# Local attention: wider score streams and the mask on VectorE; global attention: low parts and division on VectorE, exponential with bias and sums on ScalarE

**Profiler page.** How to read it: one execution, slowest core, us unless ns; L and a number is a source line. 1 busy time by engine, 2 the same in 40 slices (tenths; PEclk the granted TensorE clock), 3 DMA queues, 4 the chain that set the end, 5 groups by cost and what they waited for, 6 DMA issues and landing times.

```text
span 152.1 us, 2464 instructions; the slowest of 8 cores (143.4 to 152.1 us)
## 1 busy us (share of the span) xinstructions
PE 131.8 (87%) x939; PEld 85.4 (56%) x939; DVE 94.8 (62%) x183; ACT 58.3 (38%) x106; POOL 61.4 (40%) x60
## 2 busy tenths in 40 slices
PE   4899979949999968994799798999999989849852
PEld 4778965635437734442567555656574857527730
DVE  0544996464293261318934989792929999897542
ACT  3275423320104127332516581644537286711210
POOL 5100052191036310519303699366676648630010
PEclk9999975895599999999569999999999999995985
DMA  4478986049899989799229704928400000000001
GB/s 121 115 248 214 292 254 274 15 134 381 224 269 334 312 257 375 280 332 420 97 82 424 327 0 164 373 45 355 172 0 0 0 0 4 2 0 0 0 0 69
DMA packets 6087, 26.49 MB, mean 174 GB/s; under 512 B 1499, under 2 KB 2651, under 8 KB 3132
## 3 DMA queue, kind: packets, MB, share of 16 engines
q1 hardware_dynamic: 5644, 25.84, 49.3%
q10 hardware_dynamic: 432, 0.50, 1.3%
HBM read 26.08 MB, written 0.26 MB: 173 GB/s over the span
## 4 chain that ended last, share of the span: by engine, by line
PE 60%; DMA 13%; DVE 10%; POOL 6%; issue 5%; ACT 3%; SPq 1%; DVEq 0%; ACTq 0%; POOLq 0%
PE products L960 14%; PE products L972 11%; DMA ring<-in_weights 9%; PE products L1155 7%; PE products L1071 5%; DMA ctx_rows<-in_ctx 4%; POOL qx L585 3%; PE products L1085 3%; PE products L1040 3%; PE products L938 2%; DVE wl L287 2%; POOL wl L287 2%; PE products L1098 2%; PE products L1118 2%; DVE qx L738 2%
## 5 line engine op out<-in xcount | busy, mean ns | idle before, releaser
L585 POOL TENSOR_TENSOR qx<-qx,tables 128x256 f32<-128x256 f32 x16 | 13.9, 890 | 23.9 <-ACT qx L468 23.9
L287 POOL TENSOR_TENSOR wl<-ring,wh 128x1024 fp32r<-128x1024 f32 x8 | 23.4, 2931 | 0.0
L972 PE MATMUL products<-ring,ctxT 128*128 128x512 f32 x32 | 20.9, 767 | 0.8 <-DMA ring<-in_weights 0.8
L287 DVE TENSOR_TENSOR wl<-ring,wh 128x1024 fp32r<-128x1024 f32 x12 | 21.1, 1784 | 0.0
L273 ACT ACTIVATE wh<-ring 128x1024 fp32r<-128x1024 f32 x20 | 20.8, 1053 | 0.0
L1155 PE MATMUL products<-ring,vT 128*128 128x512 f32 x32 | 14.8, 605 | 0.0
L729 DVE TENSOR_TENSOR qx<-qx,tables 128x512 f32<-128x512 f32 x8 | 8.7, 1086 | 6.5 <-ACT qx L468 6.5
L149 POOL TENSOR_TENSOR norm_rstd<-norm_moments,norm_power 128x1 f32<-128x1 f32 x4 | 2.7, 675 | 24.6 <-DVE norm_moments L141 24.6
L745 DVE TENSOR_TENSOR S<-products,cap 128x256 f32<-128x256 f32 x8 | 3.4, 425 | 13.0 <-PE products L1098 12.9
L590 POOL TENSOR_TENSOR S<-S,srec 128x256 f32<-128x256 f32 x8 | 7.4, 925 | 9.6 <-DVE srec L757 9.6
L972 PEld LDWEIGHTS products<-ring,ctxT 128*128 128x128 f32 x32 | 6.9, 243 | 7.2 <-issue 6.1
(11 more groups left out here) (153 smaller groups left out, 251.0 us busy)
## 6 DMA issues: line engine op xcount, KB each, us to landing
ring<-in_weights SPq DMA_DIRECT2D x23, 1024.0 KB, 7.7
x<-in_x SPq DMA_DIRECT2D x1, 256.0 KB, 3.8
ctx_rows<-in_ctx SPq DMA_DIRECT2D x1, 256.0 KB, 5.5
ctxT<-in_ctxT SPq DMA_DIRECT2D x1, 256.0 KB, 9.8
tables<-in_tables SPq DMA_DIRECT2D x1, 256.0 KB, 15.7
small<-in_small ACTq DMA_DIRECT2D x1, 228.0 KB, 5.7
small<-in_small ACTq DMA_DIRECT2D x1, 136.0 KB, 3.9
PT<-in_router_A SPq DMA_DIRECT2D x1, 136.0 KB, 11.8
```

Of the source, the lines that this page charges most:

```text
L287: eng.tensor_tensor(low[:, steps], piece(*use)[:, steps], high[:, steps].bitcast(F32), ALU.subtract)\
L585: pool.tensor_tensor(qsin[:, g % 2, :, here], qraw[:, g % 2, :, there], half_table(sinq, half), ALU.mult)\
L972: last = pe.matmul(bank[:], ctxT[:, k], w[:, k], start=(k == 0), stop=(k == KT - 1))
```

**Old kernel.**

| | busy us, share of the span |
|---|---|
| TensorE products | 131.8, 87% |
| VectorE | 94.8, 62% |
| GpSimd | 61.4, 40% |
| ScalarE | 58.3, 38% |
| chain that ended last | TensorE 60%, DMA 13%, VectorE 10%, GpSimd 6% |
| one local pass of VectorE over 128x512 | 0.69 us |
| low parts, 128x1024: GpSimd x8, VectorE x12 | 2.93 us and 1.78 us each |
| division of a group by GpSimd, 128x256, x8 | 0.93 us each |
| exponential of a group on ScalarE, 128x256, x8 | 0.42 us each |
| smallest ScalarE operations, 128x1 to 128x128 | 0.19 to 0.28 us |

**Reference program.**

```python
# local: 8 heads of 8 channels, T = 512, each position sees a window of 16 keys
dots = jnp.einsum('bhdt,bhdtw->bhtw', qh, k_win) * scale
attn = jax.nn.softmax(dots, axis=-1)
out  = jnp.einsum('bhtw,bhdtw->bhdt', attn, v_win)
...
# global: 32 query heads on 8 key heads of 128, 64 rows and 64 keys a sequence
scores = jnp.einsum('bhgqd,bhkd->bhgqk', qg, k) / scale
masked = jnp.where(mask[:, None, None].astype(bool), scores, -1000000000.0)
w   = jax.nn.softmax(masked, axis=-1)
out = jnp.einsum('bhgqk,bhkd->bhgqd', w, v)
return out.reshape(bs, s, N_Q_HEADS * D_V) @ wo
```

**Modification.** In the local stage the mask products are gone; each score product streams up to 128 columns of keys instead of 32 and writes them over the columns of the blocks that come after it, which later products replace; VectorE adds the band to the finished scores into SBUF and goes on from there. In the global stage all low parts and the division are VectorE's, and GpSimd keeps the sines. The scores are negated as the mask is applied, so that their minimum is the bias of the exponential; ScalarE takes four exponentials of 64 columns per group, each with its bias, and sums on the way, so that VectorE's subtraction and summing go. The order of the parts of group 6's output weights moves.

```diff
--- before.py
+++ after.py
@@ -70,11 +70,6 @@
 SPLIT = [use for use in USES if use[0] == "q" and use[1] >= PLAIN or use[0] == "o" and use[1] >= OUT_SPLIT]
 NTH = {use: n for n, use in enumerate(SPLIT)}
 PARTS = 4
-LOW_BY = {("q", g): ("dve" if g in (0, 3) else "pool",) * 2 for g in range(4)}
-LOW_BY["q", 2] = ("dve", "pool")
-LOW_BY.update({("q", g): ("dve", "pool") for g in range(4, GROUPS)})
-LOW_BY.update({("o", g): ("dve", "pool") for g in range(OUT_SPLIT, GROUPS)})
-LOW_BY["o", GROUPS - 1] = ("dve", "dve")
 MADE_IN = {g: (("q", g + 4),) for g in range(4)}
 MADE_IN.update({g: (("o", g),) for g in range(OUT_SPLIT, GROUPS - 1)})
 MADE_IN[GROUPS - 2] += (("o", GROUPS - 1),)
@@ -198,10 +193,8 @@
         qraw, qcos, qsin, qrot = (qx[:, n * 8:n * 8 + 8].rearrange("p (i m) h t -> p i m (h t)", i=2) for n in range(4))
         qT = S0[:, 0:2].rearrange("p i (b h u) k -> p i b h (u k)", b=SEQS, h=GH)
         S1, PT1 = (S0[:, n].rearrange("p (i u m) k -> p i u (m k)", i=2, u=2) for n in (2, 3))
-        smax1, ssum1, srec1 = (t[:, 0:2].rearrange("p c (g r) -> p (c g) r", r=4) for t in (smax0, ssum0, srec0))
+        lowest1, ssum1, srec1 = (t[:, 0:2].rearrange("p c (g r) -> p (c g) r", r=4) for t in (smax0, ssum0, srec0))
         oTh, oTl = (al.sb(n, [P, 2, GH, SEQS, SEQ], F32R) for n in ("oTh", "oTl"))
-        mask_parts = oTh[:, 0].rearrange("p h b q -> p (h b q)")
-        ident_r, band_r = mask_parts[:, 0:P], mask_parts[:, P:P + SPAN]
         oT = vT[:].rearrange("p f m (b q) -> p f m b q", b=SEQS)
 
 
@@ -233,16 +226,16 @@
         t3_ps, mid_ps, wT_ps, delta_ps = (banks[0], banks[3]), banks[4], banks[5], banks[6:8]
 
         s = {n: al.sem(n) for n in (
-            "x_in", "small_in", "rest_in", "wq", "masks", "tables_in", "ctx_in", "ctxT_in", "lora_in", "b_in", "mask_in", "moe_in",
+            "x_in", "small_in", "rest_in", "wq", "tables_in", "ctx_in", "ctxT_in", "lora_in", "b_in", "mask_in", "moe_in",
             "zeroed", "tanh", "gbo", "qbias", "x_bo",
             "k0", "v0", "q0", "k0_ev", "v0_ev", "qx_act", "qx_dve", "q0_kept", "vt", "vt_ev",
-            "score0", "max0", "sub0", "exp0", "sum0", "rec0", "norm0", "norm0_last",
+            "score0", "masked0", "max0", "sub0", "exp0", "sum0", "rec0", "norm0", "norm0_last",
             "pt0", "pt0_ev", "pv0", "part", "out0", "x1",
-            "w_hi", "w_lo_dve", "w_lo_pool", "xlo",
+            "w_hi", "w_lo", "xlo",
             "a_sum", "b_sum", "aT", "aT_ev", "b_eff", "b_ev", "ones", "t1", "t1_ev", "axT", "axT_ev", "bias", "x_bias", "scaled_gate", "ffn", "x2",
             "k1", "kraw", "kcos", "ksin", "krot", "kT", "kT_ev", "v1", "v1_ev",
             "t2", "xT", "t2_ev", "q1", "qraw", "qcos", "qsin", "qrot", "qT", "qT_ev", "capped",
-            "score1", "lim1", "max1", "sub1", "exp1", "sum1", "rec1", "norm1", "pt1", "pt1_ev", "pv1", "oT_act", "oT_dve", "out1", "x3",
+            "score1", "lim1", "low1", "exp1", "rec1", "norm1", "pt1", "pt1_ev", "pv1", "oT_act", "oT_dve", "out1", "x3",
             "averager", "router_sum", "averaged", "centered", "t3", "t3_ev",
             "mid", "chain", "shifted", "expd", "weighed", "wT", "wT_ev", "delta", "x4", "g4", "stored")}
         w_in = [al.sem(f"w{n}_in") for n in range(len(USES))]
@@ -274,9 +267,7 @@
 
         def low_made(use, half):
 
-            before = [LOW_BY[u][h] for u in SPLIT[:NTH[use] + 1] for h in range(2) if (u, h) <= (use, half) or u != use]
-            by = LOW_BY[use][half]
-            return s[f"w_lo_{by}"], before.count(by)
+            return s["w_lo"], 2 * NTH[use] + half + 1
 
         def split_low(eng, half, *use):
 
@@ -476,8 +467,11 @@
                                qT_ps[:].rearrange("p (h b q) -> p h b q", h=GH, b=SEQS), ACT.Copy).then_inc(s["qT_ev"], 1)
 
             def exp1(g):
-                act.wait_ge(s["sub1"], g + 1)
-                act.activation(S1[:, g % 2], S1[:, g % 2], ACT.Exp).then_inc(s["exp1"], 1)
+                act.wait_ge(s["low1"], g + 1)
+                for r in range(4):
+                    t = rows1(S1[:, g % 2])[:, r]
+                    act.activation(t, t, ACT.Exp, bias=lowest1[:, g, r:r + 1], scale=-1.0,
+                                   accum_out=ssum1[:, g, r:r + 1]).then_inc(s["exp1"], 1)
 
             def keep_turned1(g):
                 act.wait_ge(s["pt1"], g + 1)
@@ -510,7 +504,8 @@
                     keep_q(g + 2)
                 made = MADE_IN.get(g, ())
                 for use in made[:1]:
-                    split_high(act, *use, halves=(0,))
+                    if g != GROUPS - 2:
+                        split_high(act, *use, halves=(0,))
                 keep_o(g)
                 if g + 1 < GROUPS:
                     exp1(g + 1)
@@ -520,6 +515,8 @@
                     split_high(act, *use)
                 if g + 2 < GROUPS:
                     keep_qT(g + 2)
+                if g == GROUPS - 3:
+                    split_high(act, "o", g + 1, halves=(0,))
 
             for half in range(HALVES):
                 act.wait_ge(s["t3"], half + 1)
@@ -585,24 +582,8 @@
                     pool.tensor_tensor(qsin[:, g % 2, :, here], qraw[:, g % 2, :, there], half_table(sinq, half), ALU.mult)\
                         .then_inc(s["qsin"], 1)
 
-            def divide1(g):
-                pool.wait_ge(s["rec1"], g + 1)
-                pool.tensor_tensor(rows1(S1[:, g % 2]), rows1(S1[:, g % 2]), over_keys(srec1, g), ALU.mult)\
-                    .then_inc(s["norm1"], 1)
-
-            for g in range(2):
+            for g in range(GROUPS):
                 sine(g)
-            split_low(pool, 1, "q", 2)
-            divide1(0)
-            sine(2)
-            for g in range(GROUPS):
-                if 0 < g and g + 2 < GROUPS:
-                    sine(g + 2)
-                if g + 1 < GROUPS:
-                    divide1(g + 1)
-                for use in MADE_IN.get(g, ()):
-                    if LOW_BY[use][1] == "pool":
-                        split_low(pool, 1, *use)
             norms[3].root(pool)
 
         @block.vector
@@ -612,8 +593,6 @@
             norms[0].join_parts(dve)
             norms[0].center(dve, xn[:], x[:])
             dve.wait_ge(s["rest_in"], 16)
-            dve.tensor_copy(ident_r, ident[:]).then_inc(s["masks"], 1)
-            dve.tensor_copy(band_r, band[:]).then_inc(s["masks"], 1)
 
             dve.wait_ge(s["gbo"], 1)
             dve.wait_ge(norms[0].applied, 1)
@@ -636,14 +615,19 @@
                        .then_inc(s["qx_dve"], 1)
                 mix(b_sum, "b_sum", ("lora_b", 0), half)
 
+            def mask0(c):
+                taps, scores = slots0(c)
+                dve.wait_ge(s["score0"], c + 1)
+                dve.tensor_tensor(taps, scores, band[:].rearrange("p (o k) -> p o k", o=1).broadcast_to([P, SLOTS, SPAN]),
+                                  ALU.add).then_inc(s["masked0"], 1)
+
             def largest0(c):
-                dve.wait_ge(s["score0"], c + 1)
-                dve.tensor_reduce(smax0[:, c], slots0(c)[1], AX_X, ALU.max).then_inc(s["max0"], 1)
+                dve.wait_ge(s["masked0"], c + 1)
+                dve.tensor_reduce(smax0[:, c], S0[:, c], AX_X, ALU.max).then_inc(s["max0"], 1)
 
             def less_max0(c):
-                taps, scores = slots0(c)
                 dve.wait_ge(s["max0"], c + 1)
-                dve.tensor_tensor(taps, scores, over_span(smax0, c), ALU.subtract).then_inc(s["sub0"], 1)
+                dve.tensor_tensor(S0[:, c], S0[:, c], over_span(smax0, c), ALU.subtract).then_inc(s["sub0"], 1)
 
             def total0(c):
                 dve.wait_ge(s["exp0"], c + 1)
@@ -675,6 +659,7 @@
             for half in range(HALVES):
                 pair = (SEQS * half, SEQS * half + 1)
                 for c in pair:
+                    mask0(c)
                     largest0(c)
                     less_max0(c)
                 for c in pair:
@@ -699,9 +684,9 @@
             dve.scalar_tensor_tensor(x[:], bias_ps[:], gates[:, 2:3], x[:], ALU.mult, ALU.add).then_inc(s["x_bias"], 1)
             dve.wait_ge(s["mask_in"], 32)
             flat = cap[:].rearrange("p b k -> p (b k)")
-            dve.tensor_scalar(flat, flat, 0.0, HUGE, ALU.not_equal, ALU.mult).then_inc(s["capped"], 1)
+            dve.tensor_scalar(flat, flat, 0.0, -HUGE, ALU.not_equal, ALU.mult).then_inc(s["capped"], 1)
             dve.wait_ge(s["capped"], 1)
-            dve.tensor_scalar(flat, flat, MASKED, None, ALU.add).then_inc(s["capped"], 1)
+            dve.tensor_scalar(flat, flat, -MASKED, None, ALU.add).then_inc(s["capped"], 1)
             dve.wait_ge(s["capped"], 2)
 
             dve.wait_ge(s["scaled_gate"], 1)
@@ -737,24 +722,22 @@
                     dve.wait_ge(s["qT"], g - 1)
                 dve.tensor_tensor(qrot[:, g % 2], qcos[:, g % 2], qsin[:, g % 2], ALU.add).then_inc(s["qrot"], 1)
 
-            def less_max1(g):
+            def negate1(g):
                 t = S1[:, g % 2]
                 dve.wait_ge(s["score1"], g + 1)
```

(55 more changed lines are left out.)

**Forecast.** TensorE was taken to bound most of the span, with VectorE and GpSimd holding it up at the global loop's entry and end. 155.65 - 6.8 - 3.1 = 145.8 us, stated as 146 us, 8 in 10 between 141.5 and 151.

**After the run.** Run time went down by 7.3%.

The changed kernel takes 143.93 us (median of 4 runs, 143.4 to 144.93) against 155.49 us for the kernel before (median of 4): a ratio of 0.9275, 95% interval 0.920 to 0.935. In the profiled execution (143.4 us) the slowest core's span is 141.6 us instead of 152.1 us, and the quickest core's 135.9 us instead of 143.4 us.

What follows compares the result with a forecast made beforehand.

Steps and rivals of the forecast that it cites:

- Entry of the loop: Entry of the global loop: long subtraction gone, earlier rotation, faster value products and shorter waits save 6.8 us together.
- the waits behind: Entry of the global loop, behind the rotation and value products: shorter waits, counted as 3 us saved.
- Steady groups: Middle of the global loop: TensorE stays the limit, VectorE's low parts, division, rotary and four exponentials fit beside it; no change.
- End: End of the global loop: of three low parts (5.71 us) one moves ahead, two fall to 1.30 us each; 3.1 us saved.
- Local stage: Local stage: wider records cost 1.3 us more per half, mask additions mostly fit in slack; net 0, between -2 and +3 us.
- The slower rival: Local stage: 128-column score products don't overlap, 121 ns each, masks add 2.8 us; 161 us in all; slower given 0.06.

**Why the prediction was mostly right, and where it was not.**

The kernel went from 155.5 to 143.9 us; 146 us was forecast, with 141.5 to 151 us for the range. The main cause of the gain is that GpSimd's low parts left the global loop. With those alone put back the kernel took 151.1 us, 7.2 us more, and the loop 71.4 us instead of 65.2 us. The second cause is the wider score streams: with 32 columns again and all else changed, the kernel took 147.9 us, 4.0 us more. The forecast had the first cause and put the local stage at nothing. The move of the division to VectorE was not tried by itself.

**Entry of the loop: the mechanism was right, the size somewhat high.** The forecast was 6.8 us: 2.3 us as the second queries' rotation no longer stands behind a long subtraction, 1.5 us for the value products, and 3 us for the waits behind them; 5.84 us came. The subtraction of 2.40 us was a wait for GpSimd's low part, by the timeline of the kernel before, VectorE and then GpSimd:

```profile
69.59 0.42 DVE L749 TENSOR_REDUCE smax<-S 128x4 f32<-128x256 f32 x1
...
72.36 0.68 DVE L738 TENSOR_TENSOR qx<-qx 128x512 f32<-128x512 f32 x1
```

```profile
69.82 2.34 POOL L287 TENSOR_TENSOR wl<-ring,wh 128x1024 fp32r<-128x1024 f32 x1
```

GpSimd's operation ends at 72.16 us and the rotation follows at 72.36 us. The turn of the second queries in the chain, before and after:

```profile
73.10 1.11 PE products L1085 x4
```

```profile
68.41 0.66 PE products L1061 x4
```

It now begins 1.53 us after the first masking, where it was 3.97 us: 2.4 us. The value products fell from 3.41 to 1.72 us, 1.7 us for a forecast of 1.5, and the query products behind them from 3.42 to 2.75 us. This is the clock: before, TensorE had stood idle for 2.96 us ahead of the turn, and the granted clock was 0.50 (1.2 GHz) from 73.1 to 77.6 us and 0.80 from there to 81.0 us; in the changed kernel the idle time is 0.32 us and the clock 1.00. For the waits behind, 3 us were counted; what is left is 5.84 - 2.44 - 1.69 - 0.67 = 1.0 us. So this term was mis-sized, as a wait is left that the sum doesn't have: the rotation that TensorE awaits next stands behind the division, which waits for a group's four exponentials of 347 ns (1.32 us with their sums, in ScalarE's queue behind the query copy and a high part). That division and exponentials fit beside TensorE, as was said of the steady groups, didn't hold here. The exponentials alone aren't the reason: with the old softmax arithmetic (one exponential of 256 columns, subtraction and sum on VectorE) the entry was 0.9 us longer still.

The Trainium skill, "SBUF — State Buffer", section "SBUF: two separate sides", says that a VectorE operation with two inputs in SBUF and a GpSimd operation that reads SBUF exclude each other for a whole instruction. The traces agree: with GpSimd's low parts put back, one of them ran from 69.50 to 71.85 us, and a rotation that takes 0.68 us alone began at 69.64 us and ended at 72.40 us; with idle work on GpSimd that nothing waits for, rotations took 1.46 us at the median, and the masking, whose scores come from PSUM, stayed at 0.42 us.

**Steady groups: no change was forecast, 0.87 us were lost.** The stretch from the fifth query projection to the turn of group 5's weights grew from 27.66 to 28.53 us. With the old softmax arithmetic it took 28.31 us, so the exponentials account for 0.2 us. Nearly all of the other 0.65 us lies at the turn of the queries, which takes 0.63 to 0.66 us in three groups where it took 0.44 us: the rotation now ends just ahead of it. That fits VectorE's order, in which the rotation comes behind the division with either arithmetic; another order was not tried.

**End: the size was near, by another sum.** 3.1 us were forecast and 3.78 us measured. By the forecast, of three low parts of 5.71 us one moves ahead and the other two fall to 1.30 us each. One half of group 6's did move ahead of the last division, but three still stand behind it, in 3.48 us, since GpSimd's half of group 6 came to VectorE as well. What went is TensorE's wait for them. The chains, before and after:

```profile
127.85 0.44 DVE S L745
...
132.09 3.37 DVE wl L287
135.50 1.19 PE products L960 x4
```

```profile
121.54 0.34 DVE S L730
...
124.52 0.44 PE products L1083 x2
124.96 2.10 PE products L937 x8
```

From the last masking on, the chain is back on TensorE after 2.98 us instead of 7.65 us, and no low part stands between. Ahead of that masking 0.9 us are lost: group 5's two low parts, 2.35 us, now hold it up on VectorE. That 3.1 and 3.78 us lie so close is in part luck.

**Local stage: mis-sized.** A net of 0 was forecast, from a wider stream that would cost 1.3 us a half, added mask passes hidden in slack, and a clock that "may" stay up. The cost was not there: 64 score records of up to 128 columns take 3.76 us, like 64 of 32 columns. The estimate had halved a 256-column record's share of four in 0.63 us; but one such record lasts 0.48 us itself at the median, so the 0.63 us hold more than the spacing of four. The Trainium skill, "TensorE: Matmul & The Clock Gate", section "Part 3: Packing small matmuls — row/col tiling", says that matmuls placed on different tiles of the array run at once. The score products alternate between two groups of 64 rows, and the 59 ns a record at both widths agree, though no run puts them on the same rows. The clock was the larger matter. From 12 to 21 us the granted clock is 1.00 on all eight cores with wide streams, and 0.55 to 0.99 with narrow ones in the changed kernel, where the second half's scores took 7.04 us on the slowest core. The changed local stage alone took the kernel before from 155.9 to 150.1 us; with the old one back in the changed kernel the time was 148.2 us. So the local stage is worth about 3 to 6 us, not 0: 4.3 us by the second pair, of which 1 us may be the spread between sets of runs (two of three variants with the changed local stage took about 1 us more than their longer loops explain), and 5.8 us by the first, whose interval is 3.0 to 7.4 us. That the time came out only 2 us under the forecast is in part luck: the loop gave about 1 us less than counted, and the local stage's gain, which wasn't counted, went the other way.

The slower rival, score products of 121 ns that don't overlap, is ruled out by the 59 ns a record that both widths show. The mask passes didn't all hide in slack: two of them, 0.61 us each, are in the chain of the changed kernel's slowest core, and on its quickest core the chain runs through all of VectorE's local passes, from 11.5 to 31.6 us. It fits that by these two profiles the first core to enter the loop does so later than before, at 61.7 instead of 60.3 us, and the last one earlier, at 66.9 instead of 69.6 us; the time is that of the slowest core.

**What to carry to other kernels.**

Work given to GpSimd as relief can cost more than it saves: look in the timeline for VectorE operations with two SBUF operands that last far above their shortest time, and at what GpSimd runs in the same microseconds. A product that streams few columns may be widened for nothing, as here, where a record took 59 ns at either width, and the wider stream can hold the clock, for itself and for what comes behind it; compare the granted clock over all cores, since one core's trace understated it. When sums move to ScalarE's exponentials, count the instructions and the queue that they stand in, not only VectorE's saving.

**What the runs showed of the hardware that was not expected.**

- 64 score records take 3.76 us at the upper level of the clock with 32 columns as with up to 128. But with 32 columns and all else changed, the granted clock from 12 to 21 us was 0.55 to 0.99 over the cores, and with up to 128 columns 1.00 on every core.
- An exponential of 128x64 with a sum took 347 ns, and its accumulator is read by an instruction of its own of 199 ns; the four of a group took 1.32 us, against 0.42 us for one of 128x256 without sums.
- GpSimd work that nothing waits for, about 2.3 us a group, made the kernel 8.6 us slower (152.5 against 143.9 us).
